# A sort that swaps in place with masked copies, and three dense passes written as loops

**Trace summary.** The page is one execution under the profiler, slowest core; times in us unless marked ns, Lnnn a source line. Parts: engine busy times, 40 slices in busy tenths (PEclk is TensorE's granted clock), DMA queues, the critical chain, the costliest instruction groups (busy, mean ns, idle before and its releaser), DMA issues. The chain is left out here.

```text
span 7493.8 us, 19020 instructions
## 1 busy us (share of the span) xinstructions
PE 991.8 (13%) x2150; PEld 456.2 (6%) x2150; DVE 3999.5 (53%) x4651; ACT 306.4 (4%) x555; POOL 4985.1 (67%) x4689
## 2 busy tenths in 40 slices
PE   0000000000001000000000000000000055655553
PEld 0000000000000000000000000000000022222221
DVE  8988719332322921152222222942222889999996
ACT  0000001000000100000000000000000000011110
POOL 6777770577776047736656657786777767777774
PEclk9999999855555555555555555555555578877776
DMA  4100000122221031122332333631001400000000
GB/s 139 26 12 16 16 12 25 48 65 47 65 48 26 25 120 13 13 76 18 18 24 18 18 17 44 165 66 10 10 10 30 138 15 15 17 17 18 18 15 11
DMA packets 228328, 281.45 MB, mean 38 GB/s; under 512 B 102204, under 2 KB 186798, under 8 KB 227870
## 3 DMA queue, kind: packets, MB, share of 16 engines
q0 software_dynamic: 159104, 74.86, 11.8%
q10 hardware_dynamic: 35136, 130.31, 5.0%
q1 hardware_dynamic: 34014, 75.62, 2.6%
HBM read 140.74 MB, written 141.90 MB: 38 GB/s over the span
## 5 line engine op out<-in xcount | busy, mean ns | idle before, releaser
L1423 POOL DMA_INDIRECT slot<-UL,islot x588 | 596.0, 1014 | 397.8 <-DMA islot<-dstS 210.3
L273 POOL DMA_INDIRECT slot<-T,islot x392 | 412.1, 1051 | 433.7 <-DMA islot<-dstS 309.7
L989 POOL DMA_INDIRECT R<-T,srcS x392 | 404.8, 1033 | 365.2 <-SPq L976 246.1
L1770 PE MATMUL psw<-w2g,HT 128*128 128x512 f32 x784 | 490.8, 784 | 422.7 <-DVE R L1955 422.7
L1681 POOL DMA_INDIRECT out_rows<-slot,sidxD x392 | 415.0, 1059 | 181.2 <-issue 140.1
L1703 POOL DMA_INDIRECT R<-T,srcD x392 | 423.1, 1079 | 166.8 <-issue 155.9
L292 POOL DMA_INDIRECT R<-G,srcD x392 | 444.1, 1133 | 127.0 <-issue 119.1
L303 POOL DMA_INDIRECT T<-slot,islot x392 | 411.9, 1051 | 145.5 <-issue 123.3
L292 POOL DMA_INDIRECT R<-in_x,srcD x392 | 418.8, 1068 | 130.5 <-issue 119.1
L292 POOL DMA_INDIRECT R<-in_x,dstD x392 | 422.0, 1076 | 119.4 <-issue 119.4
L1703 POOL DMA_INDIRECT R<-T,dstD x392 | 414.1, 1056 | 120.4 <-issue 120.4
(11 more groups left out here) (498 smaller groups left out, 4364.9 us busy)
## 6 DMA issues: line engine op xcount, KB each, us to landing
R<-T ACTq DMA_DIRECT2D x72, 528.0 KB, 3.6
T<-R ACTq DMA_DIRECT2D x60, 528.0 KB, 3.1
T<-R ACTq DMA_DIRECT2D x36, 512.0 KB, 3.2
T<-slot SPq DMA_DIRECT2D x28, 462.0 KB, 2.5
R<-in_x ACTq DMA_DIRECT2D x24, 512.0 KB, 3.3
R<-T ACTq DMA_DIRECT2D x24, 512.0 KB, 3.5
out_rows<-R ACTq DMA_DIRECT2D x24, 512.0 KB, 3.0
UL<-R SPq DMA_DIRECT2D x42, 224.0 KB, 1.9
```

What stands on the lines that cost most here:

```text
L273: pool.indirect_dma_start(slots[q][:, o:o + width], None, t, bass.IndirectOffsetOnAxis(ap=islots[q][:, n * C + j:n * C + j + 1], axis=0), ...
L989: pool.indirect_dma_start(into[c % 3][:, j * T1W:(j + 1) * T1W], None, T1, bass.IndirectOffsetOnAxis(ap=index[:, e:e + 1], axis=0), bounds ...
L1423: pool.indirect_dma_start(slots[q][:, j * width:(j + 1) * width], None, table, bass.IndirectOffsetOnAxis(ap=islots[q][:, j:j + 1], axis=0) ...
L1770: full = nc.tensor.matmul(psw[:, g * 512:(g + 1) * 512], HT[q][:, t * P:(t + 1) * P], w2g[:, g * 896:g * 896 + 512], start=True, stop=True)
```

**Old kernel.**

- time, median of 3 (range): 7495.48 us (7493.58 to 7501.55)
- profiled execution: its time, its span: 7495.72 us, 7493.8 us
- VectorE (DVE) busy: 3999.5 us, 53%
- GpSimd (POOL) busy: 4985.1 us, 67%
- TensorE (PE) busy: 991.8 us, 13%
- ScalarE (ACT) busy: 306.4 us, 4%

**Reference program.**

```python
x = _layernorm(x + _L0_gnn_ref(x, L0_gnn_beta, src, dst), axis=-1)   # softmax over the edges of a node
x = _layernorm(x + _L1_gnn_ref(x, L1_gnn_W1, ..., edge_index), axis=-1)  # two matmuls with batch norm
x = _layernorm(x + _L2_gnn_ref(x, edge_index), axis=-1)              # ten steps of propagation
x = _layernorm(x + _L3_gnn_ref(x, src, dst, ..., 100000), axis=-1)   # products per edge, segment sum
```

**Change tried.** The sort keeps its keys and values side by side in one tile, `KV`. A compare was seven operations that wrote to a second pair of tiles; it is now one comparison that writes a mask, a copy of the lower halves of keys and values to `held`, and two masked copies (`copy_predicated`) under a mask that is repeated for both. So the copies back from the second pair, ahead of a turn and at the end, go, and one copy takes keys and values out of PSUM. In the three dense passes VectorE's program is a loop over pairs of chunks, with the first pair and the last chunk outside of it; ScalarE's stays unrolled.

```diff
+        def dense_turns(dve, ch, s, din, dout, tmp, small, turns, total_rows=N):
+            ...
+            def chunk(i, q, n, k, first=False):
+                ...
+                dve.wait_ge(ld[q], i * 16 + 16)
+                ch.link(nc.vector.tensor_reduce(total[0:n, :], xin, AX, ALU.add))
+                ...
+                nc.vector.tensor_reduce(var[0:n, :], rows3(sq[0:n, :]), AX, ALU.add).then_inc(var_ready, 1)
+                dve.wait_ge(std_ready, k + 1)
+                ch.link(nc.vector.reciprocal(rstd[0:n, :], std[0:n, :]))
+                if not first:
+                    dve.wait_ge(st[q], i * 16)
+                nc.vector.tensor_tensor(yout, rows3(centred[0:n, :]), spread(rstd[0:n, :]), ALU.mult).then_inc(y_ready, 1)
+                dve.wait_ge(y_ready, k + 1)
+
+            full = total_rows // NODES_CH
+            assert full % 2 == 0
+            chunk(0, 0, P, 0, True)
+            chunk(0, 1, P, 1, True)
+            dve.sem_inc(turns, 1)
+            with ch.loop(1, full // 2, 8) as i:
+                for q in range(2):
+                    chunk(i, q, P, i * 2 + q)
+            chunk(full // 2, 0, width(full, total_rows), full)
...
-                        for q in range(4):
-                            b = slice(q * P, (q + 1) * P)
-                            nc.tensor.transpose(kT[:, b], K[0][:, b], ident[:, :])
-                            last = nc.tensor.transpose(vT[:, b], V[0][:, b], ident[:, :])
+                        for q in range(8):
+                            last = nc.tensor.transpose(kvT[:, q * P:(q + 1) * P], KV[:, q * P:(q + 1) * P], ident[:, :])
...
-                    dense_dve(dve, ch, ds_, din, dout, tmp, small, ALLK)
+                    dense_turns(dve, ch, ds_, din, dout, tmp, small, turns1)
...
-                    def transpose():
-                        if now[0] == 1:
-                            ch.link(nc.vector.tensor_copy(K[0][:, :], K[1][:, :]))
-                            ch.link(nc.vector.tensor_copy(V[0][:, :], V[1][:, :]))
-                            now[0] = 0
+                    def swap(stride):
+
+                        n = SORTW // 2 // stride
+                        both = KV.rearrange("p (h n t s) -> p h n t s", h=2, t=2, s=stride)
+                        kept = held[:, 0:SORTW].rearrange("p (h n s) -> p h n s", h=2, s=stride)
+                        flag = above[:, 0:SORTW // 2]
+                        flags = flag.rearrange("p (a n s) -> p a n s", a=1, s=stride).broadcast_to([P, 2, n, stride])
+                        ch.tick(v.tensor_tensor(flag.rearrange("p (n s) -> p n s", s=stride), both[:, 0, :, 0], both[:, 0, :, 1],
+                                                ALU.is_gt))
+                        ch.link(v.tensor_copy(kept, both[:, :, :, 0]))
+                        ch.link(v.copy_predicated(both[:, :, :, 0], flags, both[:, :, :, 1]))
+                        ch.link(v.copy_predicated(both[:, :, :, 1], flags, kept))
...
-                        ch.tick(nc.vector.tensor_copy(K[0][:, :], kT[:, :]))
-                        ch.link(nc.vector.tensor_copy(V[0][:, :], vT[:, :]))
-
-                    def compare(stride):
-
-                        a, b = now[0], 1 - now[0]
-                        kk, vv, kn, vn = (t[:, :].rearrange("p (n t s) -> p n t s", t=2, s=stride)
-                                          for t in (K[a], V[a], K[b], V[b]))
-                        ab, df = (t[:, :].rearrange("p (n s) -> p n s", s=stride) for t in (above, diff))
-                        ch.tick(nc.vector.tensor_tensor(df, vv[:, :, 1], vv[:, :, 0], ALU.subtract))
-                        ch.tick(nc.vector.tensor_tensor(ab, kk[:, :, 0], kk[:, :, 1], ALU.is_gt))
-                        ch.tick(nc.vector.tensor_tensor(kn[:, :, 0], kk[:, :, 0], kk[:, :, 1], ALU.min))
-                        ch.link(nc.vector.tensor_tensor(kn[:, :, 1], kk[:, :, 0], kk[:, :, 1], ALU.max))
-                        ch.link(nc.vector.tensor_tensor(df, df, ab, ALU.mult))
-                        ch.tick(nc.vector.tensor_tensor(vn[:, :, 0], vv[:, :, 0], df, ALU.add))
-                        ch.link(nc.vector.tensor_tensor(vn[:, :, 1], vv[:, :, 1], df, ALU.subtract))
-                        now[0] = b
+                        dve.wait_ge(turned, n)
+                        ch.link(v.tensor_copy(KV, kvT[:, :]))
...
-                    dense_dve(dve, ch, ds_, din, dout, dtmp, small, ALLK2, NE)
+                    dense_turns(dve, ch, ds_, din, dout, dtmp, small, turns, NE)
...
-                    dense_dve(dve, ch, ds_, din, dout, dtmp, small, ALLK)
+                    dense_turns(dve, ch, ds_, din, dout, dtmp, small, loops)
```

More of the change, by code:

```diff
@@ L241, in dense_dve @@
                 dve.wait_ge(y_ready, k + 1)
+        def dense_turns(dve, ch, s, din, dout, tmp, small, turns, total_rows=N):
+            ld, var_ready, std_ready, y_ready, st = s
+            var, std = tmp
+            total, rstd, centred, sq = small
+            def chunk(i, q, n, k, first=False):
+                xin = rows3(din[q][0:n, :], din[q].shape[1] // R)[:, :, 0:D]
+                yout = rows3(dout[q][0:n, :], dout[q].shape[1] // R)[:, :, 0:D]
+                dve.wait_ge(ld[q], i * 16 + 16)
+                ch.link(nc.vector.tensor_reduce(total[0:n, :], xin, AX, ALU.add))
+                ch.link(nc.vector.scalar_tensor_tensor(rows3(centred[0:n, :]), spread(total[0:n, :]), -1.0 / D, xin,
+                                                       ALU.mult, ALU.add))
+                ch.link(nc.vector.tensor_tensor(sq[0:n, :], centred[0:n, :], centred[0:n, :], ALU.mult))
+                nc.vector.tensor_reduce(var[0:n, :], rows3(sq[0:n, :]), AX, ALU.add).then_inc(var_ready, 1)
[14 more added lines that the diff above has]
+            chunk(full // 2, 0, width(full, total_rows), full)
         @contextmanager
@@ L574, in build, with room @@
         with ExitStack() as ctx:
[L576 to L579, removed]
+            at = iter(range(0, SCRATCH, SORTW))
+            def room(n=1):
+                first = [next(at) for _ in range(n)][0]
+                return R3[:, first:first + n * SORTW]
+            KV, held, sign = room(2), room(2), room()
+            K, V = KV[:, 0:SORTW], KV[:, SORTW:2 * SORTW]
+            place, bits, above = (room().bitcast(I32) for _ in range(3))
             prod = sb(ctx, "prod1", [P, CD])
             eps1 = sb(ctx, "eps1", [P, 1])
-            kT, vT = ps(ctx, "kT", [P, SORTW]), ps(ctx, "vT", [P, SORTW])
-            placed, turn, turned, sorted_, stored, step1, padded = (sem(ctx, n) for n in (
-                "placed1", "turn1", "turned1", "sorted1", "stored1", "dve_1", "padded1"))
+            kvT = ps(ctx, "kvT", [P, 2 * SORTW])
+            placed, turn, turned, turns1, sorted_, stored, step1, padded = (sem(ctx, n) for n in (
+                "placed1", "turn1", "turned1", "turns1", "sorted1", "stored1", "dve_1", "padded1"))
             landed = [sem(ctx, f"landed{c}_1") for c in range(NCH)]
@@ L611, in _ @@
                     sp.wait_ge(sorted_, 1)
-                    sp.dma_start(sorted_src[1:EP + 1].rearrange("(p n) -> p n", p=SORTP), K[0][0:SORTP, :]).then_inc(stored, 16)
-                    sp.dma_start(sorted_row.rearrange("(p n) -> p n", p=SORTP), V[0][0:SORTP, :]).then_inc(stored, 16)
+                    sp.dma_start(sorted_src[1:EP + 1].rearrange("(p n) -> p n", p=SORTP), K[0:SORTP, :]).then_inc(stored, 16)
+                    sp.dma_start(sorted_row.rearrange("(p n) -> p n", p=SORTP), V[0:SORTP, :]).then_inc(stored, 16)
                     sp.wait_ge(stored, 32)
@@ L664, in _ @@
                         nc.vector.memset(dout[q][:, D:R * T1W:T1W], float(EP))
-                    dense_dve(dve, ch, ds_, din, dout, tmp, small, ALLK)
+                    dense_turns(dve, ch, ds_, din, dout, tmp, small, turns1)
                     for b, t, pad in ((K, srcD, N), (V, endrow, NE)):
-                        ch.link(nc.vector.memset(b[0][:, J:SORTW], float(pad)))
-                        ch.link(nc.vector.tensor_copy(b[0][:, 0:J], t[:, :]))
+                        ch.link(nc.vector.memset(b[:, J:SORTW], float(pad)))
+                        ch.link(nc.vector.tensor_copy(b[:, 0:J], t[:, :]))
                     dve.wait_ge(placed, 2)
@@ L673, in _ @@
                     ch.link(nc.vector.memset(none1, 0.0))
[L674 to L678, removed]
-                    def transpose():
-                        if now[0] == 1:
-                            ch.link(nc.vector.tensor_copy(K[0][:, :], K[1][:, :]))
-                            ch.link(nc.vector.tensor_copy(V[0][:, :], V[1][:, :]))
-                            now[0] = 0
-                        dve.sem_inc(turn, 1)
-                        turns[0] += 1
-                        dve.wait_ge(turned, turns[0])
-                        ch.tick(nc.vector.tensor_copy(K[0][:, :], kT[:, :]))
-                        ch.link(nc.vector.tensor_copy(V[0][:, :], vT[:, :]))
@@ L691, in compare @@
```

(47 more changed lines are left out.)

**Outcome.** Change in run time: +0.45%.

The kernel with the change takes 7530.86 us (median of 8 runs, 7524.64 to 7539.1), the kernel before 7497.2 us beside it (8 runs, 7493.58 to 7501.55): 1.0045 times as long, 95% interval 1.0034 to 1.0056, some 34 us slower. The profiled execution of the kernel after took 7532.21 us, with a span of 7530.4 us.

A forecast was written before the change was run, and what follows sets the result against it. The prediction took gathers issued by GpSimd to bound the first two changed stages, and the dense pass to lie on the last one's chain. 7495 less 5 for GpSimd's pace, plus 0 to 2, gave 7491 us, range 7475 to 7506.

The forecast's parts named there:

- That VectorE isn't what the three changed places wait for: First stage and 4700 to 5240 us: VectorE waits 203.0 and 217.2 us for gathers; last stage's dense pass on the chain.
- That whatever VectorE saves or costs there is only taken from its idle time: Sort and first two dense loops: savings or costs come out of, or add to, waits of 203.0 and 217.2 us.
- That the sort's compare shrinks from 2.7 us to 2.3 to 2.6: First stage's sort: seven operations become four, 16 to 55 us less over 136 compares, all ahead of the 203.0 us wait.
- The forecast of 26 to 65 us in all, with the copies back: First stage's sort: 16 to 55 us from the compares, plus 10 us from eleven pairs of copies back that go.
- That GpSimd issues a little faster beside masked copies, one gather per 1.33 us against 1.35, 5 us less in all: First stage's sort: GpSimd's pace, read beside the join's masked copies, saves 5 us over some 300 gathers.
- That a loop turn costs 0.5 us, 6 us over 11 turns of the last stage: Last stage's dense pass: a jump idles 0.27 us in existing loops, 0.5 us with slower address work.
- That a wait of 9.8 us near the end of that dense pass takes this up: Last stage: VectorE waits once for ScalarE, which waits for a gather to land; this takes up the turns' 6 us.
- The strongest way to the other side, loop turns of 2 to 3 us and 7512 us,: Last stage: 11 turns give 22 to 33 us, less the 9.8 us wait; chance of slower overall 0.11.

**Why the prediction was wrong.**

The prediction was 7491 us, between 7475 and 7506, a gain of a few us, with a chance of 0.11 for slower. The kernel takes 7530.86 us: the change cost 34 us, 0.45%.

The main cause, outright: GpSimd issues the first stage's 784 gathers more slowly beside the new sort, since a masked copy with both its mask and its data in SBUF holds an issue that begins while it runs, and a masked copy lasts 0.9 us on average where the operations that it replaced, which hold issues too, lasted 0.42 to 0.45. GpSimd sets the end of that stage. From 220 to 640 us, in the sort, the issues last 43.5 us beyond 1.00 us each where it was 19.3 before the change; 32.4 of the 43.5 us are in issues that begin in a masked copy. With the new sort alone the kernel took 1.0038 times the time before, and the last gather was issued 27.5 us later; with only the mask moved to PSUM, it was issued 37.3 us earlier than in the changed kernel and the time was 0.9996 times that before.

- *That VectorE isn't what the three changed places wait for* (the first stage with its 784 gathers, the stage with 392 gathers, the last stage) was right for the first two: VectorE waits for gathers at the end of both, 243.5 and 217.4 us after the change. In the last stage the prediction itself puts the dense pass on the chain, and there the pass became 4.1 us longer.
- *That whatever VectorE saves or costs there is only taken from its idle time* failed. Idle time hides VectorE's own length, not what its operations do to the engine that it waits for. The second dense pass shows it as well: as a loop it is hidden by 217 us of waiting, and yet its 392 gathers took 569.1 us instead of 562.2, with the loops alone as in the full change.
- *That the sort's compare shrinks from 2.7 us to 2.3 to 2.6* held for part of the compares: it takes 2.3 us, from start to start, at strides of 4 and more (the stride is the distance in elements between the two that are compared), but 3.5 us at strides 1 and 2, which are 44 of the 136; on average it stays at 2.7. (The 2.72 us read ahead of the prediction end at the first operation between two phases, 229.57 us, not at a compare; compares that follow each other start 2.72 to 2.76 us apart, so the figure was right.) The masked copies in the sort averaged 0.91 and 0.90 us, not the 0.70 to 0.86 taken from the join; those at strides 1 and 2 take 1.3 us, and the rest 0.70 to 0.73. The forecast of 26 to 65 us in all, with the copies back, was too large: the sort ended 11 us earlier with the change, 17 us earlier (662.2 for 679.2 us) without the loops ahead of it.
- *That GpSimd issues a little faster beside masked copies, one gather per 1.33 us against 1.35, 5 us less in all* is the step that failed and that decided it. The 1.33 us came from one stretch of 56 us, in which the join undid compares with masked copies from 767 us on, after other work. Their masked copies hold issues too, but they met few: of the 30 issues from 767 to 806 us two took more than 1.1 us. In that stretch three issues mostly pass in two of the join's compares, which have no comparison and take 1.9 to 2.1 us at strides of 4 and more; in the sort a compare takes 2.3 us, and where three issues pass in two of them (from 428.10 to 432.64 us) they are 1.51 us apart. That this falling into step is why the rate did not carry over is read from the traces and was not tried by itself. Beside the sort it was one gather per 1.45 us (69 in 100 us), and the stage's last gather was issued 29.5 us later, not 5 earlier. The rows before had what was needed: the same issue takes 1.00 us at one moment and 1.5 at another, with an operation in flight that reads two tiles in SBUF, or copies from SBUF to SBUF, when it is long. These lines are from the timeline of the kernel before, in the dense pass (start, us, engine, line, operation):

```profile
77.86 1.23 DVE L240 TENSOR_TENSOR R<-R 128x1024 f32<-128x1024 f32 x1
78.43 1.52 POOL L292 DMA_INDIRECT R<-in_x,dstD  x1 [0.30 <-issue]
79.12 1.22 DVE L231 TENSOR_REDUCE R<-R 128x32 f32<-128x1024 f32 x1
80.26 1.00 POOL L292 DMA_INDIRECT R<-in_x,srcD  x1 [0.31 <-issue]
80.37 1.23 DVE L232 SCALAR_TENSOR_TENSOR R<-R 128x1024 f32<-128x1024 f32 x1
81.56 1.00 POOL L292 DMA_INDIRECT R<-in_x,dstD  x1 [0.30 <-issue]
81.63 1.22 DVE L234 TENSOR_TENSOR R<-R 128x1024 f32<-128x1024 f32 x1
```

  Issue and operation walk in step, 1.30 us against 1.26, and the issues slip in just ahead of the operations, but for one issue per chunk. In the loop, a turn puts 0.3 to 0.6 us between the last operation of a chunk (`L263`) and the first of the next (`L254`), the step is lost, and a second issue is caught, in `L255`. The timeline of the changed kernel at such a turn:

```profile
78.64 1.23 DVE L263 TENSOR_TENSOR R<-R 128x1024 f32<-128x1024 f32 x1
79.20 1.53 POOL L325 DMA_INDIRECT R<-in_x,dstD  x1 [0.30 <-issue]
...
80.37 1.22 DVE L254 TENSOR_REDUCE R<-R 128x32 f32<-128x1024 f32 x1 [0.51 <-DVE R L263]
81.04 1.00 POOL L325 DMA_INDIRECT R<-in_x,srcD  x1 [0.30 <-issue]
81.62 1.23 DVE L255 SCALAR_TENSOR_TENSOR R<-R 128x1024 f32<-128x1024 f32 x1
82.34 1.38 POOL L325 DMA_INDIRECT R<-in_x,dstD  x1 [0.30 <-issue]
```

  The loops alone cost 13.2 us (1.0018 times): 3.0 in the first stage, 6.9 in the second and 4.4 in the last, by the traces. That longer issues are the whole of the 6.9 us is seen on the pages: the 392 issues of that stage are busy for 451.1 us instead of 444.1, with the same idle time between them (127.1 and 127.0 us). Of the 7.0 us, 5.2 are in 19 issues that begin in `L255`.
- *That a loop turn costs 0.5 us, 6 us over 11 turns of the last stage*, was mis-sized a little: 0.4 us each, 4.5 us in all, and 4.1 us more than the gaps of the unrolled pass.
- *That a wait of 9.8 us near the end of that dense pass takes this up* failed. The wait's place and reason were misread. It stands in the sixth of 25 chunks, ahead of nine of the eleven turns, and it is ScalarE's own work, 13 activations and the wait for TensorE between them, not a gather:

```profile
5840.52 0.28 ACT L1811 ACTIVATE HT<-psx 128x128 f32<-128x128 f32 x1 [0.88 <-PE psx L1762]
...
5844.17 0.31 ACT L211 ACTIVATE R<-R,vec 128x32 f32<-128x32 f32 x1
```

  After the change it is 9.8 us again, and the turns' 4.1 us all reached the end of the pass (191.1 us long instead of 187.0).
- *The strongest way to the other side, loop turns of 2 to 3 us and 7512 us,* named the wrong place: turns took 0.4 us, and the new sort, which had been counted as hidden, cost 27 us when it was put in alone.

**What to carry to other kernels.**

Before work on an engine with slack is rewritten, look at whether the engine that sets the stage's end runs its instructions beside it, and compare the length of single instructions of that engine against what is in flight as they begin; a mean over a stretch hides this, since the two engines fall into step. Where GpSimd issues indirect transfers beside VectorE, count the operations with two SBUF inputs, and the copies from SBUF to SBUF, by their length, and put one input of two into PSUM where there is room: here, with the mask in PSUM, this took all of the sort's cost away, with the operations themselves unchanged. A wait is slack only for what comes before it, so its place in time is to be looked up, not only its size.

**What the runs showed of the hardware that was not expected.**

- A held issue of a gather ends a fixed time after the VectorE operation that held it, however long that is (in the first stage 0.80 to 0.92 us by kind of operation, and 0.68 us for a masked copy at stride 1 or 2). Operations with two SBUF inputs hold issues, and so does a copy from SBUF to SBUF with its one input (34 of 34 issues); `tensor_reduce` (none of 13) and a copy out of PSUM (none of 8) don't. An issue that meets none takes 1.00 us, and an operation that begins after the issue adds 0.1 us at most.
- Where an issue begins in the first 0.04 us of a masked copy, it can be the masked copy that gets longer: in 20 cases of the changed kernel's sort it took 1.37 us instead of 1.29, or 0.80 instead of 0.73, and the issue its 1.00. With the mask in PSUM no masked copy was longer for that.
- A masked copy of 512 elements takes 0.70 us at strides of 4 to 16, 0.72 to 0.73 at 32 to 256, and 1.3 us at 1 and 2. A mask in PSUM changes this little (mean 897 ns for 908).
- A loop's turn on VectorE takes 0.4 to 0.5 us here (5.4 us over 11 turns in the first stage, 4.5 over 11 in the last), seen as idle time in front of its first operation.
- Halving the masked copies, which costs VectorE 43 us more of busy time, made the kernel faster than the changed one: 1.0013 times the time before instead of 1.0045.
